# One-hots of the slot table by single token columns, with one wide product per column

### What does this kernel compute?

```python
x = x + gnn(layernorm(x), W, att, src, dst)             # graph attention, 6250 nodes x 256
xn = layernorm(x)
probs = softmax(xn @ Wr + br)                           # 8 experts
top_p, top_idx = top_k(probs, 2)
weights = top_p / top_p.sum(-1, keepdims=True)
h = gelu(einsum('end,edh->enh', xn * ln_g + ln_b, W1) + b1)     # the layer norm of the experts
y = einsum('enh,ehd->end', h, W2) + b2
x = x + (weights * take(y, top_idx)).sum(1)
```

### Which lines change?

The layout of the one-hots is turned: values lie in a row, token columns outside. Each column gets three VectorE instructions of its own (112, 128 and 112 values), which compare the row of numbers with that column's slot part as a scalar of each partition; the third also multiplies by the code as a constant. High part times code and high part times row lie side by side, so TensorE makes one product of 224 columns for a token column instead of two of 112. VectorE has 42 instructions in a chunk instead of 3, TensorE 14 products instead of 28, all into one bank of PSUM.

```diff
-        lo = sb("slot_lo", [P, 2, NT], BF16)
-        hi = sb("slot_hi", [P, 2, NT], BF16)
+        lo = sb("slot_lo", [P, 2, NT])
+        hi = sb("slot_hi", [P, 2, NT])
-        num = sb("num", [P, P, CK], BF16)
-        loHot = sb("s_loHot", [P, 2, P, CK], BF16)
-        hiHot = sb("s_hiHot", [P, 2, A, CK], BF16)
-        codeHot = sb("s_codeHot", [P, 2, A, CK], BF16)
-        rowHot = sb("s_rowHot", [P, 2, A, CK], BF16)
+        num = sb("num", [P, P], BF16)
+        loHot = sb("s_loHot", [P, 2, CK, P], BF16)
+        hiHot = sb("s_hiHot", [P, 2, CK, A], BF16)
+        valueHot = sb("s_valueHot", [P, 2, CK, 2, A], BF16)
...
-                dve.tensor_tensor(wide(hiHot[:, s, :, :], A), wide(num, A), spread(hi, A), ALU.is_equal).then_inc(hot, 1)
-                dve.tensor_tensor(wide(loHot[:, s, :, :], P), wide(num, P), spread(lo, P), ALU.is_equal).then_inc(hot, 1)
-                dve.wait_ge(hot, 3 * c + 1)
-                dve.tensor_tensor(wide(codeHot[:, s, :, :], A), wide(hiHot[:, s, :, :], A), spread(code, A), ALU.mult).then_inc(hot, 1)
+                columns = [(k, c * C + j) for k in range(2) for j in range(C)]
+                for q, (k, t) in enumerate(columns):
+                    dve.tensor_scalar(hiHot[:, s, q, :], num[:, 0:A], hi[:, k, t:t + 1], None, ALU.is_equal).then_inc(hot, 1)
+                for q, (k, t) in enumerate(columns):
+                    dve.tensor_scalar(loHot[:, s, q, :], num[:, :], lo[:, k, t:t + 1], None, ALU.is_equal).then_inc(hot, 1)
+                for q, (k, t) in enumerate(columns):
+                    dve.tensor_scalar(valueHot[:, s, q, 0, :], num[:, 0:A], hi[:, k, t:t + 1], float(64 * k + t),
+                                      ALU.is_equal, ALU.mult).then_inc(hot, 1)
...
-                act.wait_ge(hot, 3 * c + 1)
+                act.wait_ge(hot, 3 * CK * c + CK)
...
-                act.activation(rowHot[:, s, :, :], hiHot[:, s, :, :], ACT.Copy, scale=row[:, 0:1]).then_inc(rows_hot, 1)
+                act.activation(valueHot[:, s, :, 1, :], hiHot[:, s, :, :], ACT.Copy, scale=row[:, 0:1]).then_inc(rows_hot, 1)
...
-                pe.wait_ge(hot, 3 * c + 3)
+                pe.wait_ge(hot, 3 * CK * (c + 1))
...
-                    pe.matmul(cps[0][:, 0:A], loHot[:, s, :, j], codeHot[:, s, :, j], start=first, stop=last)
-                    mm = pe.matmul(cps[1][:, 0:A], loHot[:, s, :, j], rowHot[:, s, :, j], start=first, stop=last)
+                    mm = pe.matmul(sums[:, 0:2 * A], loHot[:, s, q, :], valueHot[:, s, q, :, :].rearrange("p k a -> p (k a)"),
+                                   start=first, stop=last)
```

More of the change, by code:

```diff
@@ L1413, in slot_table @@
         parts = sb("slot_parts", [P, 2, 2, NT], I32)
-        lo = sb("slot_lo", [P, 2, NT], BF16)
-        hi = sb("slot_hi", [P, 2, NT], BF16)
-        hiF = sb("slot_hiF", [P, 2, NT])
+        lo = sb("slot_lo", [P, 2, NT])
+        hi = sb("slot_hi", [P, 2, NT])
         there = sb("there", [P, 1])
-        code = sb("code", [P, 2, NT], BF16)
-        codeI = sb("codeI", [P, 2, NT], I32)
         rowI = sb("rowI", [P, 1], I32)
         row = sb("row", [P, 1])
-        num = sb("num", [P, P, CK], BF16)
-        loHot = sb("s_loHot", [P, 2, P, CK], BF16)
-        hiHot = sb("s_hiHot", [P, 2, A, CK], BF16)
-        codeHot = sb("s_codeHot", [P, 2, A, CK], BF16)
-        rowHot = sb("s_rowHot", [P, 2, A, CK], BF16)
+        num = sb("num", [P, P], BF16)
+        loHot = sb("s_loHot", [P, 2, CK, P], BF16)
+        hiHot = sb("s_hiHot", [P, 2, CK, A], BF16)
+        valueHot = sb("s_valueHot", [P, 2, CK, 2, A], BF16)
         found = sb("found", [P, 2, A])
@@ L1437, in slot_table @@
         pastI = sb("pastI", [P, A], I32)
-        cps = [ctx.enter_context(nc.psum_tensor(f"scps{k}", [P, 512], F32)) for k in range(2)]
+        sums = ctx.enter_context(nc.psum_tensor("slot_sums", [P, 512], F32))
         block = ctx.enter_context(nc.Block())
@@ L1452, in _ @@
         def _(pool):
-            pool.iota(codeI[:, :, :], pattern=[[64, 2], [1, NT]], base=0, channel_multiplier=0).then_inc(filled, 1)
             pool.iota(rowI[:, :], pattern=[[1, 1]], base=1, channel_multiplier=1).then_inc(filled, 1)
@@ L1465, in after @@
                 dve.wait_ge(step, n.n)
-            after(dve.tensor_copy(num[:, :, :], K["iota"][:, :].unsqueeze(2).to_broadcast([P, P, CK])))
+            after(dve.tensor_copy(num[:, :], K["iota"][:, :]))
             slots = K["slot"][:, :, 0:NT]
@@ L1470, in _ @@
             dve.tensor_scalar(parts[:, 1, :, :], slots, 7, None, ALU.arith_shift_right).then_inc(step, n.one())
-            dve.wait_ge(filled, 3)
+            dve.wait_ge(filled, 2)
             dve.tensor_copy(row[:, :], rowI[:, :]).then_inc(step, n.one())
             K["row_at"] = n.n
-            dve.tensor_copy(code[:, :, :], codeI[:, :, :]).then_inc(step, n.one())
             dve.tensor_scalar(there[:, :], rowI[:, :], float(TAIL), None, ALU.is_le).then_inc(step, n.one())
@@ L1477, in _ @@
             dve.tensor_copy(lo[:, :, :], parts[:, 0, :, :]).then_inc(step, n.one())
-            after(dve.tensor_scalar(hiF[:, :, :], parts[:, 1, :, :], 1.0, None, ALU.add))
-            after(dve.tensor_scalar(hiF[:, :, NT - 1], hiF[:, :, NT - 1], there[:, 0:1], None, ALU.mult))
-            after(dve.tensor_scalar(hi[:, :, :], hiF[:, :, :], -1.0, None, ALU.add))
+            after(dve.tensor_scalar(hi[:, :, :], parts[:, 1, :, :], 1.0, None, ALU.add))
+            after(dve.tensor_scalar(hi[:, :, NT - 1], hi[:, :, NT - 1], there[:, 0:1], None, ALU.mult))
+            after(dve.tensor_scalar(hi[:, :, :], hi[:, :, :], -1.0, None, ALU.add))
             for c in range(NT // C):
-                at = slice(c * C, (c + 1) * C)
                 s = c % 2
@@ L1486, in _ @@
                     dve.wait_ge(used, c - 1)
[L1488 to L1492, removed]
-                dve.tensor_tensor(wide(hiHot[:, s, :, :], A), wide(num, A), spread(hi, A), ALU.is_equal).then_inc(hot, 1)
-                dve.tensor_tensor(wide(loHot[:, s, :, :], P), wide(num, P), spread(lo, P), ALU.is_equal).then_inc(hot, 1)
-                dve.wait_ge(hot, 3 * c + 1)
-                dve.tensor_tensor(wide(codeHot[:, s, :, :], A), wide(hiHot[:, s, :, :], A), spread(code, A), ALU.mult).then_inc(hot, 1)
+                columns = [(k, c * C + j) for k in range(2) for j in range(C)]
[6 more added lines that the diff above has]
+                                      ALU.is_equal, ALU.mult).then_inc(hot, 1)
             dve.wait_ge(used, NT // C)
-            dve.tensor_copy(found[:, 0, :], cps[0][:, 0:A]).then_inc(step, n.one())
-            after(dve.tensor_copy(found[:, 1, :], cps[1][:, 0:A]))
+            after(dve.tensor_copy(found[:, :, :], sums[:, 0:2 * A].rearrange("p (k a) -> p k a", a=A)))
             dve.tensor_scalar(second[:, :], found[:, 0, :], 64.0, None, ALU.is_ge).then_inc(step, n.one())
@@ L1529, in _ @@
                 s = c % 2
-                pe.wait_ge(hot, 3 * c + 3)
+                pe.wait_ge(hot, 3 * CK * (c + 1))
                 pe.wait_ge(rows_hot, c + 1)
-                for j in range(CK):
-                    first, last = c == 0 and j == 0, c == NT // C - 1 and j == CK - 1
-                    pe.matmul(cps[0][:, 0:A], loHot[:, s, :, j], codeHot[:, s, :, j], start=first, stop=last)
-                    mm = pe.matmul(cps[1][:, 0:A], loHot[:, s, :, j], rowHot[:, s, :, j], start=first, stop=last)
+                for q in range(CK):
+                    first, last = c == 0 and q == 0, c == NT // C - 1 and q == CK - 1
+                    mm = pe.matmul(sums[:, 0:2 * A], loHot[:, s, q, :], valueHot[:, s, q, :, :].rearrange("p k a -> p (k a)"),
+                                   start=first, stop=last)
                 mm.then_inc(used, 1)
```

### What does the profiler show before the change?

The page is one execution under the profiler, slowest core; times in us unless marked ns, Lnnn a source line. Parts: engine busy times, 40 slices in busy tenths (PEclk is TensorE's granted clock), DMA queues, the critical chain, the costliest instruction groups (busy, mean ns, idle before and its releaser), DMA issues. The chain is left out here.

```text
span 2112.2 us, 38581 instructions
## 1 busy us (share of the span) xinstructions
PE 1510.0 (71%) x8406; PEld 1110.0 (53%) x8407; DVE 1340.3 (63%) x3350; ACT 1042.0 (49%) x3606; POOL 1321.3 (63%) x1207
## 2 busy tenths in 40 slices
PE   6810256666766677676666564847999999999998
PEld 6600133443434344344334342215888888888887
DVE  7612556766766676676666678854666666666665
ACT  1500267677667767757556644531333333333333
POOL 4776777777777777777777742301455556555555
PEclk9955577767767776777777776765999999999999
DMA  6412456556555655644444421538122232222231
GB/s 231 147 41 74 149 164 170 151 159 172 160 154 165 175 151 159 172 113 111 110 114 110 110 72 36 171 47 351 30 47 45 45 49 46 45 44 46 46 48 24
DMA packets 144258, 235.15 MB, mean 111 GB/s; under 512 B 36177, under 2 KB 105049, under 8 KB 141722
## 3 DMA queue, kind: packets, MB, share of 16 engines
q0 software_dynamic: 65248, 143.26, 28.7%
q1 hardware_dynamic: 78906, 90.95, 12.9%
HBM read 179.62 MB, written 56.35 MB: 112 GB/s over the span
## 5 line engine op out<-in xcount | busy, mean ns | idle before, releaser
L990 POOL DMA_INDIRECT z<-zt,srcV x832 | 801.3, 963 | 263.9 <-issue 179.5
L1083 PE MATMUL ups<-z,hot 128*128 128x260 f32 x1664 | 631.6, 532 | 205.5 <-ACT z L1008 157.5
L1008 ACT ACTIVATE z<-z 128x64 f32<-128x64 f32 x2496 | 606.6, 332 | 5.3 <-ACT z L1020 4.8
L1083 PEld LDWEIGHTS ups<-z,hot 128*128 128x128 f32 x1664 | 397.0, 260 | 401.4 <-DVE acc L887 227.5
L887 DVE TENSOR_TENSOR acc<-ups,acc 128x260 f32 x832 | 349.6, 420 | 240.3 <-PE ups L1083 221.8
L1612 POOL DMA_INDIRECT out_dram<-y,dest x112 | 232.7, 2078 | 243.1 <-ACT y L1713 218.2
L1648 PE MATMUL hps<-exT,w 128*128 128x256 f16 x2736 | 310.3, 274 | 6.8 <-issue 5.5
L1659 PE MATMUL yps<-w,hparts 128*128 x2688 | 302.6, 273 | 0.0
L1648 PEld LDWEIGHTS hps<-exT,w 128*128 x2736 | 267.1, 98 | 43.2 <-issue 11.0
L1659 PEld LDWEIGHTS yps<-w,hparts 128*128 128x128 f16 x2688 | 262.8, 98 | 30.0
L1701 ACT ACTIVATE h<-hps,b1T 128x256 f32<-128x256 f32 x456 | 185.1, 472 | 61.7 <-PE hps L1648 45.9
(11 more groups left out here) (323 smaller groups left out, 1510.2 us busy)
## 6 DMA issues: line engine op xcount, KB each, us to landing
wraw<-in_L_ffn_W_dram SPq DMA_DIRECT2D x64, 256.0 KB, 4.1
wsplit<-wparts SPq DMA_DIRECT2D x64, 256.0 KB, 3.2
w<-wsplit SPq DMA_DIRECT2D x16, 1024.0 KB, 22.0
z<-zt,srcV POOLq DMA_INDIRECT x832
xnd<-xnorm SPq DMA_DIRECT2D x7, 896.0 KB, 4.9
x<-in_x_dram SPq DMA_DIRECT2D x6, 896.0 KB, 10.0
out_dram<-x SPq DMA_DIRECT2D x6, 896.0 KB
zt<-zsb SPq DMA_DIRECT2D x7, 520.0 KB, 3.2
```

What stands on the lines that cost most here:

```text
L990: pool.indirect_dma_start(out=z[:, g % 2, j, :], out_offset=None, in_=zt[:, :], in_offset=bass.IndirectOffsetOnAxis(ap=K["srcV"][:, n:n + ...
L1008: ins = act.activation(part, part, ACT.Copy, scale=z[:, h, j, D + hd:D + hd + 1])
L1083: pe.matmul(ups[j % NB][:, 0:ZW], hot[:, (j // HB) % 2, j % HB, :], z[:, h, j, :], start=True, stop=True).then_inc(multiplied, 1)
```

### What were the times without the change?

| what | us |
|---|---|
| three runs, median (lowest to highest) | 2112.01 (2111.83 to 2112.74) |
| the profiled execution's own time | 2113.99 |
| its span | 2112.2 |
| first one-hot of the table starts (L1494) | 1418.95 |
| first and last product of the table start (L1534, L1535) | 1422.23, 1462.52 |
| weight transfers issued (L1447) | 1416.71 to 1444.22 |
| small tables of the experts issued (L1592 to L1595) | 1466.44 to 1468.54 |
| first gather of tokens starts (L1623) | 1467.10 |
| first product of the experts (L1648) | 1477.82 |

### What was expected?

TensorE paces the table before; afterwards the weight transfers bound the experts' start, with TensorE's remaining 630 us unchanged. The sum is 2112.0 - 2.2, about 2109.8 us, range 2107.0 to 2113.0.

### Faster or slower?

The kernel needs nearly the same time, 0.25% more.

The changed kernel takes 2116.51 us (median of 11 runs, 2115.17 to 2119.51) against 2111.83 us before in runs beside it: a ratio of 1.0025, 95% interval 1.0016 to 1.0034, so 4.7 us slower. The profiled execution of the change took 2116.00 us, its span is 2114.3 us.

A forecast was written before the change was run, and what follows sets the result against it.

The forecast's parts named there:

- VectorE's term: In the table, 294 short VectorE instructions at 0.09 us for 112 values: 3.8 us a chunk, 27 us in all instead of 44.
- The strongest way to slower: Table: scalar from memory, one value per ns, 7.5 us a chunk, table about 11 us later, 2123 us; slower by over 0.2%: 0.16.
- That little of a faster table reaches the end: After the table, which ends some 15 us earlier: small tables still wait behind the weights, so only 2.2 us are saved.
- a floor for the experts' start: Experts' small tables, queued behind the weight transfers, land only when the weights are through, at about 1469 us, however early issued.
- the first transposes: TensorE's start in the experts, claimed at about 1471 us instead of 1473.19, by saving the later wait for the first gather.
- the eight gathers: First gathers, about 1.06 MB at some 350 GB/s, about 3 us, run beside the weights and push them to about 1469.
- That the change relieves TensorE: In the table, loads of TensorE's weights halve from 196 products taking 40.3 us, shifting the pace towards VectorE.

### Why was the prediction wrong?

The kernel took 4.7 us more; predicted were 2.2 us less, because VectorE was to need only 27 us for the table.

The main cause is VectorE's cost for a short instruction. The change gives VectorE 294 comparisons of 112 or 128 values, and each takes 0.159 to 0.163 us from start to start, so a chunk (one of seven) takes 6.71 us, where TensorE's products had set some 5.8 us a chunk before. The loop over the seven chunks went from 43.99 to 49.93 us, and a quicker preparation gave back 1.0. With the turned layout and the wide product kept and the one-hots made by three instructions a chunk again, the kernel took 2107.84 us instead of 2116.51 (2111.93 for the kernel before, in runs beside it); with the column by column comparisons kept and only the products split in two again, it took 2116.32 us.

**VectorE's term was mis-sized.** The prediction took 0.09 us for 112 values, 27 us for the whole table. Of that, 0.03 us were the values, at 3.3 per ns, and 0.06 us a fixed cost. The fixed cost came from an f32 instruction of 256 values at 0.336 us, by a rate of one value per ns that none of its rows showed. (The prediction calls these comparisons; they are the layer norm's subtraction and multiplication, with two scalars of each partition. And 0.336 less 256 values at one ns is 0.08, not 0.06. With 0.08 its estimate would have been about 34 us instead of 27, still less than the 44 before.) The rate for the values was nearly right: in the changed kernel they cost about 0.27 ns each. The fixed cost was not: it is about 0.13 us. With a constant in place of the scalar an instruction took 0.098 us, near the prediction's figure; so 0.061 us of each, 18 us over 294 instructions, was the reading of the scalar from memory. With one semaphore increment for fourteen comparisons instead of fourteen an instruction took 0.159 us as before, so the increments are not the cause. Rows of the kernel before gave a warning. Single instructions, with 2 values and a scalar from memory and with 8 values and a constant, took 228 and 171 ns:

```profile
L1480 DVE TENSOR_SCALAR slot_hiF<-slot_hiF,there 128x2 f32<-128x2 f32 x1 | 0.2, 228 | 0.0
...
L1312 DVE TENSOR_SCALAR ntileI<-upto 128x8 int32<-128x8 f32 x1 | 0.2, 171 | 0.0
```

These are lengths of instructions, not times from start to start, but their difference of 57 ns is close to the 61 ns measured.

The Trainium skill, "VectorE: DVE Perf Modes", section "The TRN2 errata — SBUF-src ops pay a fixed extra latency per instruction", says that many small tiles pay a latency each where a large one pays it once, and gives 58 cycles as the fixed part. By that, 112 values four at a time would be an estimated 0.09 us; the trace agrees with the kind of cost and nearly with the size for a constant (0.098), but with a scalar of each partition 0.159 was measured, and the measurement decides.

**The strongest way to slower had the right place and the wrong rate.** The prediction's rival was that with the scalar read from memory VectorE does only one value per ns, 7.5 us a chunk, and that the table ends 11 us later. The scalar was the right suspect, and 6.71 us a chunk is not far off, but the values were not slow; the fixed part was. The table ended 4.9 us later, counted from the end of routing.

**That little of a faster table reaches the end was right, and even too hopeful.** The prediction held that the experts' small tables, behind the weights in one queue, set a floor for the experts' start. With comparisons against a constant (which leaves the table of slots empty) and different rows gathered, the table ended 12.9 us earlier than before and the kernel took 2112.14 us, ratio 0.9997 (0.9987 to 1.0006). The experts' small tables waited behind the weights and landed 16.2 us after issue instead of 2.0. The prediction put the first transposes 54.3 us after the weights begin (1471 against 1416.7); they came after 55.6, and before the change after 56.5. So with nearly its own figure for VectorE the gain was 0.9 us at that point, not 2.2, and in the kernel's time none could be told from the noise. The prediction had the weights through 52.3 us after they begin, with 3 us of that for the eight gathers; TensorE could use the small tables after 55.1. How much of the difference is the tables' own way (2.0 us where nothing stood before them) and how much the gathers' was not separated.

The Trainium skill, "DMA: Bandwidth & Descriptors", section "Queues, rings and completion order", says that each DMA engine takes a ring's descriptors in order; the 16.2 us agree.

**That the change relieves TensorE was right, but not by its fewer weight loads.** In the old layout one product of 224 columns took 0.40 us, as much as two of 112 (0.206 each). In the new layout two of 112 took 0.093 each and one of 224 took 0.185. All this is at the same granted clock of 0.50. What halved TensorE's time is the turned layout, with neighbouring values in a row instead of 28 bytes apart; the merging gave nothing. Both operands of a product were turned together, so which of them counts stays open.

The Trainium skill, "SBUF — State Buffer", section "Door 1: The DMA port swizzle", says that accesses keep the full rate only while they hit the same 16-byte line again; 0.40 against 0.185 us agrees with that, though no run here tried another stride.

### What carries over to other kernels?

Before cutting a wide instruction into many short ones, take the fixed cost from rows with few values and with the same kind of operand; a split of one length into rate and remainder can hide it, and a scalar read from memory has a price of its own (here 0.061 us). Merging two products saved nothing here in either layout, while making the operands contiguous halved their time: look at the layout first. The turned layout did pay (4.1 us) once VectorE made the one-hots with three instructions a chunk. And when a stage is to end earlier, ask what its successor waits for in a queue: here 12.9 us of a faster table were lost behind the weight transfers.

### What was not expected of the hardware?

The granted clock in short bursts. Before, with TensorE busy through the table, it was 0.50 (1.2 GHz) throughout. In the changed kernel the windows of a burst of products and of the idle time behind it read (length, busy times of PE, PEld, DVE, ACT, POOL, granted clock, DMA share, GB/s):

```profile
1429.42:1432.20 2.78, 2.78 (x14) 1.95 (x14) 2.78 (x19) 0.58 (x1) 0.00 (x0) 0.50 1.01 427
1432.25:1436.10 3.85, 0.00 (x0) 0.00 (x0) 3.85 (x25) 0.97 (x1) 0.00 (x0) 0.94 1.00 423
```

The mean clock in the table's loop rises to 0.71 on the page's scale, but only because the idle time counts at nearly full clock; the products themselves run at 0.50. With three instructions a chunk one burst was granted the full 2.4 GHz throughout, after 2.4 idle us at 0.89:

```profile
1436.40:1438.80 2.40, 0.00 (x0) 0.00 (x0) 2.40 (x3) 0.42 (x1) 0.00 (x0) 0.89 1.01 427
1438.88:1440.40 1.52, 1.52 (x14) 1.26 (x14) 1.52 (x1) 0.00 (x0) 0.00 (x0) 1.00 1.01 426
1440.50:1444.20 3.70, 0.00 (x0) 0.00 (x0) 3.70 (x4) 1.60 (x1) 0.00 (x0) 0.94 1.01 423
1444.22:1447.00 2.78, 2.78 (x14) 1.94 (x14) 2.78 (x2) 1.10 (x1) 0.00 (x0) 0.50 1.00 424
```

Its 14 products took 1.52 us instead of 2.78. It is not the only one: a later burst of that run took 1.86 us at a mean of 0.78, and with comparisons against a constant two bursts of each run took 1.52 to 1.53 us. Why those bursts and not the others, these runs do not tell. VectorE set the pace, so those ahead of the last chunk moved nothing.

Gathering one and the same row in every gather held the small tables back until 60.5 us after the weights began (1475.16 against 1414.62 in that timeline), where gathers of different rows gave 55.1. With the one row the DMA engines moved 166 to 329 GB/s between 1458 and 1472 us at a busy share of 0.88 to 1.14; with different rows they moved 356 to 419 GB/s between 1458 and 1467 us. The two runs differ only in the rows gathered, but the run with the one row was made once, and why one row is slower was not tried.
